# Decoder layer on one core: two written-out pipelines rolled into hardware loops, with waits moved onto semaphore increments

## The chip, the core and the metric

The kernel runs on one core of one Trainium2 chip. The core has five engines with a queue of instructions each: PE (TensorE, matmuls), DVE (VectorE), ACT (ScalarE), POOL (GpSimd, which also starts gathers) and SP (SyncE, which only starts DMAs). They meet through semaphores alone. The metric is the time of one execution in device microseconds; lower is better.

## The reference

One pre-norm decoder layer on x of 16 x 256 x 512, float32, in three residual parts:

```python
x = x + attn(layernorm(x))            # Q, K, V of 512; softmax of causal, of 4-token means, and of the 64 largest
x = x + xattn(layernorm(x), ctx, ctx, mask)   # x as 256 channels x 512 places, 8 heads of 32, relative bias in a window of 4
x = x + ffn(layernorm(x))             # below

q = (x @ Wq.T).reshape(b, n, 2, HEADS, DIM_KEY)
sim = einsum('pbnhd,hkpd->pbnhk', q, keys)      # 2 x 8 heads x 128 keys
scores, indices = the largest pair per head     # one row of 8192 for each head
gate = relu(scores)
hidden = x @ W_in.T
lin = einsum('bnd,bnhkd->bnhk', x, in_a[indices]) * gate
hidden = gelu(hidden + einsum('bnhk,bnhkd->bnd', lin, in_b[indices]))
lout = einsum('bnhk,bnhkd->bnhk', hidden, out_a[indices]) * gate
out = hidden @ W_out.T + einsum('bnhk,bnhkd->bnd', lout, out_b[indices])
```

## The kernel before, in words

`decoder_layer` (L1680) runs two passes, each a block in which every engine has its own program.

`attention_pass` (L58) does the self-attention and the cross-attention of the 16 batches. It is a software pipeline of rounds b = -1 to 17. A round has 32 steps s; in a round the first half of self-attention works on batch b + 1, the second half on batch b, cross-attention on r = b - 1 and its output on b - 2. The class `At` (L88) says at which step each piece stands, and that fixes the order of every engine. In a round PE makes 8 groups of scores (L566), turns 32 tiles of probabilities (L576), spreads the reciprocal sums (L582), weighs the values (L592) and does projections through the helper `product` (L544). DVE adds scores to `added` and takes the maximum (`top_score`, L1056), and finds the 64 largest by 16 pairs of a maximum and a replacement with a drain behind each (`take_top`, L992). ACT takes exponentials (L871) and empties PSUM (L877 and others). POOL builds `added` (`add_band`, L486). SP moves bands of relative scores through DRAM, and ACT starts copies that lay the expert tables side by side (L786).

`expert_pass` (L1145) does the last part in 32 rounds of 128 tokens. In a round PE computes the similarities of round r + 2 (L1382), the dense products (L1394, L1422) and two of the heads (L1404). DVE multiplies gathered rows with the tokens (`product_in`, L1564), takes the largest of each head (`largest`, L1515) and its index (`find`, L1520) for round r + 2, sums six heads into hid (`sum_in`, L1583), multiplies with the second gathered rows (`product_out`, L1593), gates (`gated`, L1558) and sums (`sum_out`, L1601; `finish`, L1620). POOL gathers 8 rows of 6 KB per token for each of in_rows and out_rows (L1338, L1347). Tokens come through a ring of 4 tiles.

Semaphores count up over the whole kernel, and each wait names a count worked out from the round: `a_job` and `t_job` number the uses of PSUM banks. `rounds` (L338 and L1259) calls the round function for every round in Python, so that the program holds all rounds one behind the other and all counts are constants. A wait written ahead of an instruction is carried by that instruction; only a second one stands as an instruction of its own, shown as EVENT_SEMAPHORE. `self_wait` (L31) is a drain of the engine. The functions accept a round that is not an int: `first_in_round` (L99) and the like then answer yes.

Of the kernel before, what the change touches and what calls it, by code (L numbers as in the profile page):

```python
# [57 lines left out]
def attention_pass(nc, w, x2_dram, x3_dram, rows_in, rows_out, rows_laid):  # L58
# [116 lines left out]
    with ExitStack() as ctx:  # L175
# [137 lines left out]
        x3_stored = sem("x3_stored")  # L313

# [23 lines left out]
        def rounds(round_):  # L338

            for b in range(-1, B + 2):  # L340
                round_(b, b % 2)
# [4 lines left out]
        def _(sp):  # L346
# [47 lines left out]
            def write_relative(b):  # L394

                sp.wait_ge(t_emptied, t_job(b, "REL")[1] + 1)
                for group in (GROUPS - 2, GROUPS - 1):
                    wait(sp, band_loaded[group % 2], band_count(b - 1, group))
                sp.dma_start(rel_scratch[0:P * ROW].rearrange("(p c) -> p c", c=ROW),
                             rel_pad[:].rearrange("p s w -> p (s w)")).then_inc(rel_written, 16)  # L400
                sp.wait_ge(rel_written, 16 * b + 16)

            def store(dram, tile, ready, stored, r, per_round=1):
                sp.wait_ge(ready, (r + 1) * per_round)
                sp.dma_start(dram[bass.ds(r * S, S), :].rearrange("(t p) n -> p t n", p=P),
# [22 lines left out]
            rounds(round_)  # L428
# [4 lines left out]
        def _(pool):  # L433
# [30 lines left out]
            def add_bo(b, p, t):  # L464

                if t == 0:
                    if isinstance(b, int) and b == 0:
                        pool.wait_ge(f_emptied, f_job("BO") + 1)
                    pool.wait_ge(xn_ready, b * TT + TT)
                nc.gpsimd.tensor_tensor(x_in[:, p, t, :], x_in[:, p, t, :], b_o[:], ALU.add).then_inc(xbo_ready, 1)  # L470

            def load_x(b, p):

                pool.wait_ge(a_emptied, a_job(b - 2, "ATT", TT - 1) + 1)
                pool.dma_start(x_in[:, p, :, :], w["x"][b].rearrange("(t p) n -> p t n", p=P)).then_inc(
                    x_loaded[p], 16)

            def load_c(b):
                pool.wait_ge(cv_done, b)
                pool.dma_start(c_in[:], w["ctx"][b].rearrange("(t p) n -> p t n", p=P)).then_inc(c_loaded, 16)  # L480

            def load_mask(b):
                wait(pool, mask_used, b)
                pool.dma_start(mask_in[:], w["mask"][b].partition_broadcast(P)).then_inc(mask_loaded, 16)

            def add_band(r, s, p):  # L486
# [8 lines left out]
                wait(pool, s_emptied, r * STEPS + s - 1)  # L495
                if g < 2 and group == 0:
# [41 lines left out]
            rounds(round_)  # L538

        @block.tensor  # L540
        def _(pe):
# [231 lines left out]
            rounds(round_)  # L773

        @block.scalar
        def _(act):
# [175 lines left out]
            rounds(round_)  # L952

        @block.vector
        def _(dve):
# [36 lines left out]
            def take_top(b, step):  # L992
# [735 lines left out]
```

## Time and profile before

| | us |
|---|---|
| median of 3 runs (lowest, highest) | 2674.92 (2672.92, 2675.58) |
| the profiled execution | 2672.92 |
| its span, first to last instruction | 2670.8 |
| PE busy | 2398.7 (90%) |
| DVE busy | 2056.3 (77%) |
| ACT busy | 1091.6 (41%) |
| POOL busy | 1085.2 (41%) |
| mean granted TensorE clock | 0.981 of 2.4 GHz |

An engine is busy while it executes; semaphore, register, branch and DMA-issuing instructions do not count. The shares are means over two passes with different limits: the attention pass ends at about 1450 us, a short preparation of weights follows to about 1560 us, and the rest is the expert pass.

### The profile page before, as it was taken

What the parts mean: (1) busy time and instruction counts of PE and PEld (TensorE: products, weight loads), DVE (VectorE), ACT (ScalarE), POOL (GpSimd) and SP (SyncE); (2) the same over time, 40 slices, a digit from 0 to 9 for tenths busy, and PEclk for the clock granted to TensorE, in tenths of its full rate; (3) what the DMA queues carried; (4) which work ended last, traced back from release to release, by engine and by line L of the source; (5) the groups of instructions that cost most, each with busy time, mean ns of one, the idle gap of its engine ahead of it and who ended that gap; (6) DMA issues with size and microseconds to landing.
All of it is one profiled execution on the core that took longest, in us unless ns stands there. A gap on an engine that the chain in (4) does not pass through costs nothing. (4 is left out here: it accounts for less than half of the span.)

```text
span 2670.8 us, 40492 instructions
## 1 busy us (share of the span) xinstructions
PE 2398.7 (90%) x12792; PEld 1319.9 (49%) x12792; DVE 2056.3 (77%) x5959; ACT 1091.6 (41%) x2559; POOL 1085.2 (41%) x1486
## 2 busy tenths in 40 slices
PE   6889999999999999999885989999999999999975
PEld 4455555555555555555553634444444444444432
DVE  1466776667766677666743179999999999999997
ACT  2266666666666666666664211111111111111110
POOL 1133332333323333233322145555555556555552
PEclk9999999999999999999998999999999999999997
DMA  3044454444544445544444889999999999999996
GB/s 107 13 125 118 127 152 150 134 118 128 153 149 133 119 127 153 149 133 119 125 144 150 292 324 383 384 384 384 387 386 390 383 383 388 382 385 380 384 374 247
DMA packets 303939, 630.83 MB, mean 236 GB/s; under 512 B 162800, under 2 KB 167920, under 8 KB 303728
## 3 DMA queue, kind: packets, MB, share of 16 engines
q0 software_dynamic: 79616, 423.66, 41.2%
q1 hardware_dynamic: 190320, 103.92, 13.6%
q10 hardware_dynamic: 33792, 100.67, 11.4%
q8 instruction: 104, 1.70, 0.3%
q14 instruction: 107, 0.88, 0.1%
HBM read 581.99 MB, written 146.80 MB: 273 GB/s over the span
## 5 line engine op out<-in xcount | busy, mean ns | idle before, releaser
L1061 DVE CUSTOM_DVE_ANT_0 scores<-s_bank,added 128x512 f32<-128x512 f32 x512 | 350.3, 687 | 228.0 <-PE s_bank L566 181.4
L1382 PE MATMUL l_bank<-fold,xn_tf 128*128 128x512 f32 x1024 | 452.1, 595 | 7.3 <-ACT xn_tf L1457 7.3
L1347 POOL DMA_INDIRECT out_rows<-rows_out,rows_now x256 | 313.9, 1226 | 313.1 <-DVE res L1617 235.2
L871 ACT ACTIVATE probs<-scores,nmx 128x512 f32<-128x512 f32 x512 | 373.0, 729 | 115.6 <-DVE nmx L1061 109.6
L504 POOL TENSOR_TENSOR added<-mask_add,band 128x136 f32<-128x136 f32 (+1 forms) x512 | 248.3, 487 | 336.0 <-DVE nmx L1061 334.8
L877 ACT COPY prob_t<-t_bank 128x512 f32<-128x512 f32 x512 | 299.2, 585 | 203.0 <-PE t_bank L576 202.4
L1338 POOL DMA_INDIRECT in_rows<-rows_in,rows_now x256 | 310.6, 1213 | 158.9 <-DVE hid L1589 91.4
L1470 ACT COPY sims<-l_bank 128x512 f32<-128x512 f32 x128 | 74.3, 581 | 619.2 <-PE l_bank L1382 609.0
L576 PEld LDWEIGHTS t_bank<-ident,probs 128*128 128x128 f32 x2048 | 233.9, 141 | 175.5 <-issue 119.5
L1382 PEld LDWEIGHTS l_bank<-fold,xn_tf 128*128 128x128 f32 x1024 | 195.1, 191 | 252.9 <-issue 244.9
L576 PE MATMUL t_bank<-ident,probs 128*128 128x128 f32 x2048 | 313.8, 280 | 5.8 <-ACT prob_t L877 3.4
L1597 DVE CUSTOM_DVE_ANT_0 out_rows<-out_rows,hid 128x1024 f32<-128x1024 f32 x256 | 306.6, 1217 | 2.2 <-ACT hid L1483 2.2
L1422 PE MATMUL out_ps<-w_out,hid_t 128*128 128x512 f32 x512 | 230.5, 603 | 10.5 <-ACT hid_t L1488 10.5
L1394 PE MATMUL hid_ps<-w_in,xn_kept 128*128 128x512 f32 x512 | 225.0, 592 | 1.5 <-DVE hid L1589 1.5
L503 POOL COPY added<-mask_add 128x128 f32<-128x128 f32 (+2 forms) x224 | 71.6, 320 | 333.8 <-DVE nmx L1061 326.9
L1589 DVE SCALAR_TENSOR_TENSOR hid<-in_rows,lin,hid 128x1024 f32<-128x1024 f32 x160 | 202.6, 1266 | 0.4
L566 PE MATMUL s_bank<-ck,cq 32*128 32x512 f32 x1024 | 147.9, 647 | 33.0 <-DVE nmx L1061 31.5
L1404 PE MATMUL hid_ps<-in_rows,diag 128*128 128x512 f32 x256 | 124.1, 629 | 51.2 <-ACT diag L1477 51.2
L1567 DVE CUSTOM_DVE_ANT_0 in_rows<-in_rows,xn_ring 128x512 f32<-128x512 f32 x256 | 161.3, 686 | 0.2 <-issue 0.2
L1394 PEld LDWEIGHTS hid_ps<-w_in,xn_kept 128*128 128x128 f32 x512 | 97.2, 190 | 124.5 <-issue 124.5
L1422 PEld LDWEIGHTS out_ps<-w_out,hid_t 128*128 128x128 f32 x512 | 95.5, 191 | 126.9 <-issue 108.6
L1516 DVE TENSOR_REDUCE top<-sims 128x4 f32<-128x512 f32 x128 | 86.0, 672 | 72.0 <-ACT sims L1470 68.9
(179 smaller groups left out, 3663.9 us busy)
## 6 DMA issues: line engine op xcount, KB each, us to landing
rows_in<-in_in_b_dram ACTq DMA_DIRECT2D x16, 2048.0 KB, 9.2
rows_out<-in_out_a_dram ACTq DMA_DIRECT2D x16, 2048.0 KB, 8.9
rows_in<-in_in_a_dram ACTq DMA_DIRECT2D x16, 1024.0 KB, 5.9
rows_out<-in_out_b_dram ACTq DMA_DIRECT2D x16, 1024.0 KB, 5.6
x_scratch<-x SPq DMA_DIRECT2D x32, 512.0 KB, 7.7
rel_scratch<-rel_pad SPq DMA_DIRECT2D x16, 640.0 KB, 3.0
band<-rel_scratch SPq DMA_DIRECT2D x512, 20.0 KB, 2.0
prob_scratch<-probs SPq DMA_DIRECT2D x512, 20.0 KB, 2.3
```

The lines of the kernel that those rows point to most:

```text
L504: nc.gpsimd.tensor_tensor(added[:, s % 2, lo:hi], mask[:, lo:hi], band[:, group % 2, g, lo - first:hi - first], ALU.add).then_inc(added_re ...
L576: ins = nc.tensor.transpose(bank[:, k * P:(k + 1) * P], src[:, k * P:(k + 1) * P], ident[:])
L871: nc.scalar.activation(prob_tile(s % PSLOTS), scores[:, s % 2, :], ACT.Exp, bias=nmx[:, s:s + 1], scale=-1.0, accum_out=lsum[:, s:s + 1]). ...
L877: nc.scalar.copy(prob_t[:, n // HPT % 2, n % HPT, :, :].rearrange("p k q -> p (k q)"), bank[:]).then_inc(t_emptied, 1)
L1061: nc.vector.tensor_tensor_reduce(out=scores[:, s % 2, :], in0=s_bank[s % HPT][:, 0:L], in1=added[:, s % 2, :], scale=-1.0, scalar=-NEG, op ...
L1338: nc.gpsimd.indirect_dma_start(in_rows[:, place_in(h, odd), :], None, rows_in, bass.IndirectOffsetOnAxis(rows_now[:, odd, h:h + 1], 0)).th ...
L1347: nc.gpsimd.indirect_dma_start(out_rows[:, h, :], None, rows_out, bass.IndirectOffsetOnAxis(rows_now[:, odd, h:h + 1], 0)).then_inc(out_lo ...
L1382: ins = nc.tensor.matmul(l_bank[c % 2][:], xn_t[:, k, :], fold[:, k, c * BANK:(c + 1) * BANK], start=(k == 0), stop=(k == KD - 1))
L1394: ins = nc.tensor.matmul(hid_ps[:, n * BANK:(n + 1) * BANK], xn_kept[:, k, :], w_in[:, k, n * BANK:(n + 1) * BANK], start=(k == 0), stop=F ...
L1422: ins = nc.tensor.matmul(out_ps[:], hid_t[:, k, :], w_out[:, k, :], start=(k == 0), stop=(k == KF - 1))
L1589: nc.vector.scalar_tensor_tensor(out=hid[:], in0=in_b[:, h, :], scalar=lin[:, h:h + 1], in1=hid_ps[:] if h == VE_HEADS[0] else hid[:], op0 ...
L1597: nc.vector.tensor_tensor_reduce(out=out_a[:, h, :], in0=out_a[:, h, :], in1=hid[:], scale=1.0, scalar=0.0, op0=ALU.mult, op1=ALU.add, acc ...
```

## The change

Both `rounds` and the loop of gathers take the engine and write only the first and last rounds in Python. The rounds between are one body in a hardware loop (`Fori`), entered with a register as round number: in the attention pass b = 2 to 13 as 6 turns of two rounds, in the expert pass r = 4 to 27 as 6 turns of four rounds, and for POOL's gathers r = 2 to 29 as 14 turns of two. Wait counts in a body are worked out from the register. And at 24 places in the round functions an increment of a new semaphore, `gate`, which nobody waits for, stands behind the waits; the waits ahead of it are carried by it and no more by the instruction that follows. It stands in the written-out rounds too.

```diff
-        def rounds(round_):
-            for b in range(-1, B + 2):
+        def rounds(round_, eng):
+            for b in (-1, 0, 1):
+                round_(b, b % 2)
+            with eng.Fori(1, B // 2 - 1) as i:
+                round_(2 * i, 0)
+                round_(2 * i + 1, 1)
+            for b in range(B - 2, B + 2):
                 round_(b, b % 2)
...
                 wait(dve, exp_done, r * STEPS + s - 1)
+                dve.sem_inc(gate, 1)
                 nc.vector.tensor_tensor_reduce(
                     out=scores[:, s % 2, :], in0=s_bank[s % HPT][:, 0:L], in1=added[:, s % 2, :],
...
-        def rounds(step):
-            for r in range(ROUNDS):
+        def rounds(step, eng):
+            for r in range(RING):
+                step(r, r)
+            with eng.Fori(1, ROUNDS // RING - 1) as i:
+                for j in range(RING):
+                    step(RING * i + j, j)
+            for r in range(ROUNDS - RING, ROUNDS):
                 step(r, r % RING)
...
+                    nc.gpsimd.sem_inc(gate, 1)
                     nc.gpsimd.indirect_dma_start(
                         out_rows[:, h, :], None, rows_out,
                         bass.IndirectOffsetOnAxis(rows_now[:, odd, h:h + 1], 0)).then_inc(out_loaded[h], 16)
...
-            for r in range(ROUNDS):
-                gathers(r, r % 2)
+            gathers(0, 0)
+            gathers(1, 1)
+            with pool.Fori(1, ROUNDS // 2 - 1) as pair:
+                gathers(2 * pair, 0)
+                gathers(2 * pair + 1, 1)
+            gathers(ROUNDS - 2, 0)
+            gathers(ROUNDS - 1, 1)
...
             def tops_known(r, c):
                 dve.wait_ge(topped, CHUNKS * r + c + 1)
+                dve.sem_inc(gate, 1)
...
                 dve.wait_ge(what, r * HEADS + last)
+                dve.sem_inc(gate, 1)
                 return nc.vector.tensor_tensor(used[:, some], used[:, some], gates[:, slot % 2, some], ALU.mult)
...
                     dve.wait_ge(in_b_used, r * len(VE_HEADS) + h)
+                dve.sem_inc(gate, 1)
                 nc.vector.scalar_tensor_tensor(out=hid[:], in0=in_b[:, h, :], scalar=lin[:, h:h + 1],
...
                 dve.wait_ge(out_loaded[h], 16 * r + 16)
+                dve.sem_inc(gate, 1)
                 nc.vector.tensor_tensor_reduce(out=out_a[:, h, :], in0=out_a[:, h, :], in1=hid[:],
...
                     dve.wait_ge(out_b_used, r * HEADS + h - 1)
+                dve.sem_inc(gate, 1)
                 base = out_ps if in_bank else (x_res if h == 0 else res)
```

The other increments stand in the same way behind the waits of `write_relative`, `store`, `keep_causal`, `add_bo`, `load_x`, `load_c`, `load_mask`, `add_band`, `take_top`, `invert`, `load_tokens`, `load_residual`, `gathers` and `sims_full`. Lines of the changed kernel are numbered some 18 higher in the attention pass and some 38 higher in the expert pass.

What is added in the built program, in numbers for one round: on DVE in the expert pass 6 stops before and 36 in the loop body, with 22 register instructions; on PE in the attention pass about 54 stops before, and in the body of two rounds 34 stops and 199 register instructions, many of which carry a wait. DVE executes some 600 instructions in the body of its expert loop.

DVE near the end of an expert round, where lout is gated and the next rows are picked, before (the names in brackets are the semaphores waited for ahead of the instruction; stops are not rows of their own):

```order
L1562 TENSOR_TENSOR lout<-lout,gates 128x5 [waits out_a_used]
L1542 TENSOR_SCALAR gates<-score 128x8 [waits scored,lout_gated]
L1545 TENSOR_SCALAR rows<-row_f 128x8 [waits rows_taken]
L1617 SCALAR_TENSOR_TENSOR out_ps<-out_rows,lout,out_ps 128x512 [waits out_filled,lout_gated]
L1617 SCALAR_TENSOR_TENSOR res<-out_rows,lout,res 128x512 [waits out_b_used]
```

The same place on DVE now, in the fourth round of the loop body:

```order
L1600 TENSOR_TENSOR lout<-lout,gates 128x5 [waits out_a_used]
L1705 REGISTER_ALU
L1579 TENSOR_SCALAR gates<-score 128x8 [waits scored,lout_gated]
L1582 TENSOR_SCALAR rows<-row_f 128x8 [waits rows_taken]
L1658 SCALAR_TENSOR_TENSOR out_ps<-out_rows,lout,out_ps 128x512 [waits lout_gated,out_filled]
L1658 SCALAR_TENSOR_TENSOR res<-out_rows,lout,res 128x512 [waits out_b_used]
L1654 REGISTER_ALU
```

No arithmetic has changed its place; register instructions stand between. Eight rows further a REGISTER_ALU and a COMPARE_AND_BRANCH of L1282 end the body.

PE at a group of scores in an attention round, before:

```order
L566 MATMUL s_bank<-ck,cq 128x512 [waits s_emptied]
L566 MATMUL s_bank<-ck,cq 128x512 x3
L576 MATMUL t_bank<-ident,probs 128x128 [waits exp_done,t_emptied]
L576 MATMUL t_bank<-ident,probs 128x128 x3
L592 MATMUL acc_bank<-prob_t,cv 32x128 [waits t_emptied,linv_kept]
L592 MATMUL acc_bank<-prob_t,cv 32x128 x15
```

The same group now, at the top of the loop body on PE (rows named ISA without tiles are several register computations in one instruction):

```order
L39 ISA [waits t_emptied]
L581 MATMUL s_bank<-ck,cq 128x512 [waits s_emptied]
L581 MATMUL s_bank<-ck,cq 128x512 x3
L39 ISA
L588 ISA [waits t_emptied]
L591 MATMUL t_bank<-ident,probs 128x128 [waits exp_done]
L591 MATMUL t_bank<-ident,probs 128x128 x3
L602 ISA
L603 REGISTER_ALU [waits linv_kept]
L607 MATMUL acc_bank<-prob_t,cv 32x128 [waits t_emptied]
L607 MATMUL acc_bank<-prob_t,cv 32x128 x15
```

The matmuls keep their order. One of the two waits of a group is now carried by the register instruction ahead of it.

## Rows read from the trace of the kernel before

**Rows 1.** The page: span, busy time of each engine, and DMA share in 40 slices.
```profile
span 2670.8 us, 40492 instructions
PE 2398.7 (90%) x12792; PEld 1319.9 (49%) x12792; DVE 2056.3 (77%) x5959; ACT 1091.6 (41%) x2559; POOL 1085.2 (41%) x1486
DMA  3044454444544445544444889999999999999996
```

**Rows 2.** Windows: attention stretch and expert stretch, busy time of each engine (instructions).
```profile
core 0: us, PE busy (x) PEld busy (x) DVE busy (x) ACT busy (x) POOL busy (x), PEclk, DMA share, GB/s
250.00:1250.00 1000.00, 922.86 (x7238) 579.82 (x7239) 705.03 (x2278) 654.22 (x1620) 330.15 (x696) 1.00 0.47 137
1700.00:2500.00 800.00, 757.31 (x1931) 340.18 (x1930) 796.84 (x2089) 139.14 (x253) 462.81 (x391) 1.00 0.98 385
```

**Rows 3.** Source L671, matmuls that run once in each attention round (nanoseconds; first and last start).
```profile
L671 PE MATMUL t_bank<-rel_k,cq x256: 196/279/300, 132.4 to 1364.6; 128*128 128x36 f32 x128
```

**Rows 4.** Waits of PE in the attention stretch: who waited for whom, total, times, longest.
```profile
PE s_bank L566 <- DVE nmx L1061: 15.4, 25, 1.0
PE a_bank L544 <- ACT g_t L803: 12.7, 12, 1.1
PE acc_bank L582 <- DVE linv_wide L1073: 12.1, 12, 1.0
...
PE a_bank L544 <- ACT mix_t L839: 2.9, 12, 0.2
```

**Rows 5.** Groups by line, DVE, expert stretch: xcount, busy, mean ns, idle before.
```profile
L1589 DVE SCALAR_TENSOR_TENSOR hid<-in_rows,lin,hid 128x1024 f32<-128x1024 f32 x115 | 145.5, 1265 | 0.0
```

**Rows 6.** Timeline of DVE, one expert round: start, duration, instruction.
```profile
2014.51 1.27 DVE L1589 SCALAR_TENSOR_TENSOR hid<-in_rows,lin,hid_ps 128x1024 f32<-128x1024 f32 x1
2015.70 0.08 DVE L1521 MATCH_VALUE_LOAD place<-top,sims 128x8 f32 x1
...
2015.97 1.26 DVE L1589 SCALAR_TENSOR_TENSOR hid<-in_rows,lin,hid 128x1024 f32<-128x1024 f32 x1
...
2024.37 0.66 DVE L1516 TENSOR_REDUCE top<-sims 128x4 f32<-128x512 f32 x1
2025.06 0.09 DVE L1521 MATCH_VALUE_LOAD place<-top,sims 128x8 f32 x1
...
2040.61 0.75 DVE L1617 SCALAR_TENSOR_TENSOR out_ps<-out_rows,lout,out_ps 128x512 f32<-128x512 f32 x1
2041.39 0.69 DVE L1622 TENSOR_TENSOR res<-out_ps,res 128x512 f32<-128x512 f32 x1
...
2049.33 1.27 DVE L1589 SCALAR_TENSOR_TENSOR hid<-in_rows,lin,hid_ps 128x1024 f32<-128x1024 f32 x1
```

**Rows 7.** Timeline of DVE, attention round, two instructions with a drain between them.
```profile
704.08 0.42 DVE L998 MAX8 best<-left 128x8 f32<-128x256 f32 x1
704.58 0.09 DVE L1003 MATCH_VALUE_LOAD left<-best,left 128x8 f32 x1
```

**Rows 8.** Source views: stops and a register move in engine queues, nanoseconds min/median/max.
```profile
L39 PEldq EVENT_SEMAPHORE  x268: 51/51/568, 15.9 to 2652.1; - x134
L39 DVEq EVENT_SEMAPHORE  x586: 21/50/1408, 149.5 to 2655.7; - x196
L460 POOLq MOVE  x32: 29/29/35, 63.0 to 1258.0; - x32
```

**Rows 9.** The page, DMA queues: packets, MB, share of 16 engines.
```profile
q8 instruction: 104, 1.70, 0.3%
q14 instruction: 107, 0.88, 0.1%
```

**Rows 10.** DMA issues: size, median us from issue to landing.
```profile
b_q<-in_attn_bq_dram SPq DMA_DIRECT2D x1, 2.0 KB, 1.7
xn_ring<-x_scratch SPq DMA_DIRECT2D x32, 256.0 KB, 7.4
```

More of the change, by code:

```diff
@@ L313, in attention_pass @@
         x3_stored = sem("x3_stored")
+        gate = sem("gate")
         weights = [(w_q, w["attn_Wq"]), (w_k, w["attn_Wk"]), (w_v, w["attn_Wv"]), (w_o, w["attn_Wo"]),
@@ L398, in write_relative @@
                     wait(sp, band_loaded[group % 2], band_count(b - 1, group))
+                sp.sem_inc(gate, 1)
                 sp.dma_start(rel_scratch[0:P * ROW].rearrange("(p c) -> p c", c=ROW),
@@ L426, in round_ @@
                     near_back(r)
-            rounds(round_)
+            rounds(round_, sp)
             sp.wait_ge(x2_stored, B * 16)
@@ L479, in load_c @@
                 pool.wait_ge(cv_done, b)
+                nc.gpsimd.sem_inc(gate, 1)
                 pool.dma_start(c_in[:], w["ctx"][b].rearrange("(t p) n -> p t n", p=P)).then_inc(c_loaded, 16)
@@ L483, in load_mask @@
                 wait(pool, mask_used, b)
+                nc.gpsimd.sem_inc(gate, 1)
                 pool.dma_start(mask_in[:], w["mask"][b].partition_broadcast(P)).then_inc(mask_loaded, 16)
@@ L495, in add_band @@
                 wait(pool, s_emptied, r * STEPS + s - 1)
+                nc.gpsimd.sem_inc(gate, 1)
                 if g < 2 and group == 0:
@@ L537, in _ @@
             nc.gpsimd.memset(probs[:], 0.0).then_inc(probs_zeroed, 1)
-            rounds(round_)
+            rounds(round_, pool)
         @block.tensor
@@ L772, in _ @@
             fold_scores()
-            rounds(round_)
+            rounds(round_, pe)
         @block.scalar
@@ L951, in _ @@
             act.wait_ge(f_emptied, f_job("U") + 1)
-            rounds(round_)
+            rounds(round_, act)
         @block.vector
@@ L1141, in _ @@
             dve.wait_ge(f_emptied, f_job("U") + 1)
-            rounds(round_)
+            rounds(round_, dve)
 def expert_pass(nc, w, x2_dram, x3_dram, out, rows_in, rows_out, rows_laid):
@@ L1249, in expert_pass @@
         res_stored = sem("res_stored")
+        gate = sem("gate_f")
         def nothing_after(r, ahead):
@@ L1285, in load_tokens @@
                 wait(sp, in_a_used, (r - RING + 1) * HEADS)
+                sp.sem_inc(gate, 1)
                 sp.dma_start(xn[:, slot, :], tokens(x3_dram, r)).then_inc(xn_loaded[slot], 16)
@@ L1290, in load_residual @@
                 wait(sp, res_ready, r)
+                sp.sem_inc(gate, 1)
                 sp.dma_start(x_res[:], tokens(x2_dram, r)).then_inc(xres_loaded, 16)
@@ L1316, in _ @@
                 load_tokens(r, r)
-            rounds(step)
+            rounds(step, sp)
             sp.wait_ge(res_stored, 16 * ROUNDS)
@@ L1337, in gathers @@
                         wait(pool, in_b_used, (r - 1) * len(VE_HEADS) + n - len(PE_HEADS) + 1)
+                    nc.gpsimd.sem_inc(gate, 1)
                     nc.gpsimd.indirect_dma_start(
@@ L1346, in gathers @@
                     wait(pool, out_b_used, (r - 1) * HEADS + h + 1)
+                    nc.gpsimd.sem_inc(gate, 1)
                     nc.gpsimd.indirect_dma_start(
@@ L1444, in _ @@
             turn_tokens(2, 2)
-            rounds(step)
+            rounds(step, pe)
         @block.scalar
@@ L1510, in _ @@
             take_tokens(2)
-            rounds(step)
+            rounds(step, act)
         @block.vector
@@ L1588, in sum_in @@
                     dve.wait_ge(in_b_used, r * len(VE_HEADS) + h)
+                dve.sem_inc(gate, 1)
                 nc.vector.scalar_tensor_tensor(out=hid[:], in0=in_b[:, h, :], scalar=lin[:, h:h + 1],
@@ L1596, in product_out @@
                 dve.wait_ge(out_loaded[h], 16 * r + 16)
+                dve.sem_inc(gate, 1)
                 nc.vector.tensor_tensor_reduce(out=out_a[:, h, :], in0=out_a[:, h, :], in1=hid[:],
@@ L1614, in sum_out @@
                     dve.wait_ge(out_b_used, r * HEADS + h - 1)
+                dve.sem_inc(gate, 1)
                 base = out_ps if in_bank else (x_res if h == 0 else res)
@@ L1676, in _ @@
             self_wait(dve)
-            rounds(step)
+            rounds(step, dve)
 def decoder_layer(nc, w, out):
```

6 lines of the change are left out of this document (added).

## Prediction, made blind

> **What bounds the kernel now.** I read the page first. The span is 2670.8 us, and the row of DMA shares shows two stages: 3 to 5 tenths, then 9 tenths from slice 25 on [rows 1]. Those are the attention pass and the expert pass, so I read one window in each.
>
> Attention, 250 to 1250 us: PE is busy 922.9 of 1000 us, DVE 705.0, ACT 654.2 and POOL 330.2 [rows 2]. A matmul group that runs once per round starts first at 132.4 and last at 1364.6, 15 rounds later, so a round takes 1232.2 / 15 = 82.1 us [rows 3]. The window holds 12.2 rounds. PE is idle 77.1 us in it, 6.3 us a round. The waits that the profile names there are ten groups with 145 waits, 12 a round, led by waits for DVE and ACT [rows 4]. So PE bounds this stage, with many short handshakes between it and engines that have a third of their time free.
>
> Expert, 1700 to 2500 us: DVE is busy 796.8 of 800 us [rows 2]. The first accumulation of hid starts at 2014.51 and again at 2049.33, so a round takes 34.82 us, and that group has no idle time before it [rows 5, 6]. The DMA engines are 98% busy too, yet DVE never waits for a gather. DVE alone sets the time; whatever is put into its chain is added to the span.
>
> **The change, part by part.** No arithmetic and no transfer of data changes; 16 rounds of attention with their lead-in (b from -1 to 17) stay written out at b = -1, 0, 1 and 14 to 17 and become a loop of 6 turns over b = 2 to 13. The 32 expert rounds stay written out at 0 to 3 and 28 to 31 and become 6 turns of four rounds. Three things are added: stops (an increment of gate that carries a wait formerly carried by the compute instruction), register arithmetic for wait counts, and 5 taken branches in each loop on each engine.
>
> (A) Stops on DVE in the expert pass. They stand in written-out rounds too. There are about 30 a round, but nearly all wait for something that was finished an instruction earlier. The hid chain shows it: each accumulation waits for the one before, and between them stands an index search, which starts at 2015.70, so that the next accumulation starts at 2015.97, 0.19 us after the earlier one ended at 2015.78 [rows 6]. A stop fits in there. It shows only where an instruction waits for the one directly ahead. A wait inside the instruction costs 0.03 us there: 2024.37 + 0.66 to 2025.06, and 2040.61 + 0.75 to 2041.39 [rows 6]. Before does not show the new form, but it shows a sequencer stop between two DVE instructions: a drain, from 704.08 + 0.42 to 704.58, 0.08 us [rows 7]. The difference is 0.05 us. I count three such places a round (the index searches behind the first and the last largest, and the gating of lout): 3 x 0.05 x 32 = 4.8 us. Bounds: 0 if the instruction queue swallows them, 30 x 0.05 x 32 = 48 us if every stop shows. Less than 0 is excluded, since every operand is ready as late as before. I take 4.8, since a neighbour covers the rest; if that cover fails on the five gaps of the hid chain alone, 8 us come on top.
>
> (B) DVE's back edges in the expert pass. Before has no loop, so only bounds can be given. Instructions come in by DMA: 104 packets with 1.70 MB, and 107 with 0.88 MB [rows 9]; 40492 instructions [rows 1] in 2.58 MB is 64 bytes each. The loop body of DVE is some 600 instructions as executed, 38 KB, nearly five packets of 8.2 KB, and its start may have to be fetched again. The nearest prices are the landing of a small transfer, 1.7 us, and of one that starts in the busy expert pass, 7.4 us [rows 10]. The last two instructions ahead of the branch, 0.75 and 0.69 us [rows 6], are in the queue meanwhile and cover about 1.4 us. One branch costs between 0 and 6.0 us. I take 2.0, nearer to the small transfer, since a packet goes to one DMA engine while the token load spreads over all: 5 x 2.0 = 10 us, bounds 0 and 30.
>
> (C) Handshakes in the attention loop. On PE, stops and register instructions go from about 54 to about 116 a round (233 in the built body of two rounds). One that carries a wait holds back the matmuls behind it. A stop on PE takes 51 ns, a register move on POOL 29 ns [rows 8]. If all 62 added ones showed, that would be 62 x 0.051 = 3.2 us a round, 38 us over 12 rounds; if PE's queue hides them all, 0. I expect them where PE already waits for another engine, 12 times a round [rows 4]: one more step on PE and one on the engine waited for, 0.1 us together, so 12 x 0.1 x 12 = 14 us. DVE gets about 50 more such instructions a round, 50 x 0.05 = 2.5 us; its 295 idle us of 1000 [rows 2] cover that, and without them it would be 30 us over the loop. ACT's register arithmetic stands ahead of waits and is covered the same way. POOL's stops precede additions that fill a third of its time. The DMA issues from SP, POOL and ACT keep their order; behind them are transfers with microseconds of room.
>
> (D) Back edges in the attention pass. PE's instruction packets come at 1.70 MB / 104 = 16.3 KB [rows 9]; its share of 0.3% of 16 engines over the span is 128 us, or 1.2 us a packet. With the 1.7 us of a small landing a refill costs 2.9 us, less about 1 us of matmuls in the queue: 2 us x 5 = 10 us, bounds 0 and 30. The other engines turn back at nearly the same moment, so their refills overlap with it.
>
> The Trainium skill bears on B and D. Runtime: NRT & Kernel Launch, section Instruction fetch mechanics, says that a taken branch whose target lies outside the two pages held stalls until a DMA has brought the page. By that rule each of the ten edges costs a DMA, which is what B and D assume. It gives pages of 16 KiB; rows 9 agree for one queue (16.3 KB) and not for the other (8.2 KB). Advanced Engine Details and Errata, section Control Flow Timing, gives a compare-and-branch about 108 ns: with that alone B and D would be an estimated 1 us together and the sum 20 us instead of 39.
>
> Sum: 4.8 + 10 + 14 + 10 = 39 us on a span of 2670.8 us. The profiled run took 2672.92 us, 2.1 above its span, and the median of the runs is 2674.92, 2.0 above that. So 2674.9 + 39 = 2714 us.
>
> **Rivals.**
> Everything hides. PE's and DVE's queues swallow stops and branches, and only A remains. For it: DVE and ACT have a third of their time free in attention, and a stop takes 21 to 51 ns. Against it: in the expert pass DVE has no free time at all. 2675 + 2 to 6, so 2679 us. It decides where no block of instructions is fetched twice.
>
> Register instructions are dear. One that carries a wait cannot be passed, and each is executed by the sequencer before the next matmul or DVE instruction is queued, at 0.1 us rather than 0.03 to 0.05. Attention: 62 x 0.1 x 12 = 74 us. Expert: about 22 register instructions and 30 stops a round, of which ten show at 0.1 us: 32 us. With the back edges 20 us: 2675 + 126 = 2801 us; half of that gives 2740, where this meets my forecast's upper side. For it: no row of before has a register computation on PE or DVE. Against: the moves that are shown are short.
>
> Faster. The written-out program brings in 2.58 MB of instructions; a loop body that stays in the instruction memory needs no new packets. The packets take 0.3% + 0.1% of the 16 engines [rows 9], 10.7 us of the span, and they compete with gathers at 98% load. If each of those microseconds stood on the path and the stops were hidden, the time would be 2664 us. It decides in the expert pass, and only if DVE waits for gathers there; it does not [rows 5], so I give it little.
>
> The change does what it says: the same rounds run in the same order. There is no rival in that.
>
> **How the numbers follow.** My case, 0.62: 2714 us, its own range 2690 to 2745. Everything hides, 0.12: 2679. Register instructions dear, 0.22: 2745 to 2801. Faster, 0.04: 2664. The range that should hold the time 8 times in 10 runs from 2682 to 2780: it leaves out the faster case, most of the hidden one and the top of the dear one. 0.2% is 5.3 us, what a measurement of this kernel can tell from no change. Slower by more: my case, the dear one and a part of the hidden one, 0.89. Within 0.2%: 0.07. Faster: 0.04.
>
> **What would show each step right or wrong.** A: gaps of about 0.08 us on DVE behind a largest and ahead of the gating of lout, and an expert round of 34.97 us instead of 34.82; rounds much longer than 35.2 us would mean stops that nothing covers. B: one gap of 1 to 4 us on DVE at the first instruction of every fourth expert round, and none elsewhere. C: attention rounds in the loop about 1.2 us longer than 82.1, the written-out rounds hardly; PE's wait rows with the same names and longer totals. If written-out rounds grow as much as looped ones, it is the stops and not the registers. D: a gap on PE of about 2 us every second round. I am wrong in kind if rounds in the loop are as long as before, or if the added time lies in waits for a DMA of data.

## The result, and the profile after

The changed kernel takes 2765.15 us (median), the kernel before 2675.25 in the same comparison: ratio 1.0333, 95% interval 1.0307 to 1.0358. That is 90 us slower. The forecast was 39 us slower: the direction was right and the time lies in the wide range (2682 to 2780), but the size was less than half of what came, and the main case's own range (up to 2745) missed.

The page, with the queues that bring instructions, and the two windows that answer to [rows 1, 2, 9] (the expert window begins 30 us later, since the stage begins 40 us later):

```profile
span 2765.9 us, 47489 instructions
PE 2422.7 (88%) x12792; PEld 1328.5 (48%) x12792; DVE 2073.4 (75%) x5959; ACT 1093.5 (40%) x2559; POOL 1009.2 (36%) x1486
q8 instruction: 102, 1.67, 0.3%
q14 instruction: 156, 1.28, 0.1%
...
250.00:1250.00 1000.00, 899.38 (x7007) 563.18 (x7006) 687.98 (x2197) 632.59 (x1567) 317.20 (x673) 1.00 0.46 133
1730.00:2530.00 800.00, 721.58 (x1805) 323.17 (x1804) 752.85 (x1961) 130.03 (x237) 383.23 (x370) 0.97 0.93 360
```

DVE, which had 3 us of idle time in 800 of the expert pass, now has 47. Two source rows tell the stages apart; the first answers to [rows 3]:

```profile
L686 PE MATMUL t_bank<-rel_k,cq x256: 196/279/300, 134.5 to 1407.3; 128*128 128x36 f32 x128
L1628 DVE SCALAR_TENSOR_TENSOR hid<-in_rows,lin,hid_ps x32: 1268/1271/1282, 1602.2 to 2737.8; 128x1024 f32<-128x1024 f32 x32
```

Attention, 15 rounds: 1272.8 us instead of 1232.2, so 40.6 more. Expert pass, from the first to the last accumulation of hid: 1135.6 instead of 1081.3 us (1561.8 to 2643.1 before), so 54.3 more. Together that is 94.9 of the 95.1 us between the two spans. Both stages are slower, and each in two ways, which the starts of the same two groups show round by round:

| | before | after, plain round | after, round behind a back edge |
|---|---|---|---|
| attention | 83.3 to 83.7 | 84.8 to 85.2 in the loop | 87.7, 88.7, 87.4, 87.8, 88.7 |
| expert | 34.82 | 35.36, in the loop and outside | 44.13, 44.31, 41.50, 43.25, 42.00 |

So the five back edges cost 7.7 us each in the expert pass (38.4 in all) and 3.1 each in attention (15), and what every round pays is 16 us and 25 us. These are numbers of one execution: in the profiled executions of `e11_pe_flat` and `e16_act_pad40` to `e18_act_pad120` below, whose DVE runs the same expert loop, the five edges cost 34 to 35 us.

**A back edge on DVE.** Timeline of DVE and of PE (start, duration, idle before), then the source row of the loop on both queues:

```profile
1876.96 0.69 DVE L1663 TENSOR_TENSOR res<-out_ps,res 128x512 f32<-128x512 f32 x1
1884.09 0.69 DVE L1605 CUSTOM_DVE_ANT_0 in_rows<-in_rows,xn_ring 128x512 f32<-128x512 f32 x1 [6.44 <-issue]
...
1886.99 6.71 PE L1439 MATMUL hid_ps<-in_rows,diag 128*128 128x512 f32 x8 [7.99 <-ACT diag L1512]
...
1893.84 1.28 DVE L1628 SCALAR_TENSOR_TENSOR hid<-in_rows,lin,hid_ps 128x1024 f32<-128x1024 f32 x1 [2.22 <-issue]
...
1924.60 3.70 PE L1439 MATMUL hid_ps<-in_rows,diag 128*128 128x512 f32 x8 [1.39 <-ACT diag L1512]
...
L1282 ACTq COMPARE_BRANCH  x1: 59/59/59, 1861.4 to 1861.4; - x1
L1282 ACTq FUSED_REGOPS  x1: 50/50/50, 1861.6 to 1861.6; - x1
L1282 PEldq COMPARE_BRANCH  x1: 251/251/251, 1861.7 to 1861.7; - x1
L1282 DVEq COMPARE_BRANCH  x1: 63/63/63, 1877.0 to 1877.0; - x1
L1282 DVEq FUSED_REGOPS  x1: 128/128/128, 1883.7 to 1883.7; - x1
```

The branch itself is short. DVE's queue then does nothing for 6.7 us, until the first register instruction of the next turn. The five first gaps are 6.44, 6.79, 4.82, 5.71 and 5.80 us. A second gap follows at the first accumulation of hid: 2.22, 2.02, 1.21, 2.02 and 0.70 us. It is PE's: PE waits 8 us for what DVE should have produced, and then needs 6.71 us for eight matmuls that take 3.70 in a plain round. Over the five edges PE waits 6.4 to 8.4 us and the eight matmuls take 5.2 to 6.7. Sum of both gaps: 37.7 of the 38.4 us. ACT and PE go on at once in this stage.

**The clock in that stretch**, and the share of the DMA engines (the two numbers ahead of the GB/s), in three windows: behind an attention edge, in DVE's gap, and behind it:

```profile
396.00:399.00 3.00, 0.87 (x6) 0.32 (x8) 0.14 (x1) 0.78 (x3) 1.29 (x4) 1.00 0.22 38
1877.00:1884.00 7.00, 2.00 (x5) 0.57 (x3) 0.65 (x1) 0.00 (x0) 4.86 (x7) 0.92 1.00 399
1884.00:1894.00 10.00, 7.00 (x10) 2.94 (x11) 7.61 (x29) 1.16 (x3) 0.32 (x1) 0.55 1.00 408
```

**A stop on DVE**, two places of a plain expert round [rows 6]:

```profile
2089.46 0.66 DVE L1551 TENSOR_REDUCE top<-sims 128x4 f32<-128x512 f32 x1
2090.27 0.09 DVE L1556 MATCH_VALUE_LOAD place<-top,sims 128x8 f32 x1
...
2102.70 0.08 DVE L1637 DVE_READ_ACCUMULATOR2_ANT lout<- 128x1 f32 x1
2102.93 0.17 DVE L1600 TENSOR_TENSOR lout<-lout,gates 128x5 f32<-128x5 f32 x1
```

From the end of the largest (2090.12) to the search 0.15 us, before 0.03; from the last sum of lout to its gating 0.15, before 0.04 (2037.49 + 0.09 to 2037.61). Each is 0.11 longer.

**Waits of PE** in 250 to 1250 us, answering to [rows 4] (total, times, longest):

```profile
PE s_bank L581 <- DVE nmx L1078: 25.3, 35, 0.9
PE acc_bank L597 <- DVE linv_wide L1091: 16.9, 20, 1.3
PE a_bank L559 <- ACT g_t L818: 10.6, 11, 1.0
PE s_bank L581 <- issue: 10.3, 5, 2.2
```

The two waits for DVE grew by 9.9 and 4.8 us, that for ACT did not. The new wait for "issue" is PE's own back edge, five times 2.06 us.

### The profile page after: what moved, and what is told of

It reads as the page before. It is cut to its first block and busy times, and to the rows that moved or that the text cites. A ratio compares the mean times of both kernels' runs of the same rounds, so it can differ in the third digit from the quotient of the medians.

```text
span 2765.9 us, 47489 instructions
## 1 busy us (share of the span) xinstructions
PE 2422.7 (88%) x12792; PEld 1328.5 (48%) x12792; DVE 2073.4 (75%) x5959; ACT 1093.5 (40%) x2559; POOL 1009.2 (36%) x1486
## 3 DMA queue, kind: packets, MB, share of 16 engines
q0 software_dynamic: 79616, 423.66, 40.1%
## 5 line engine op out<-in xcount | busy, mean ns | idle before, releaser
L1377 POOL DMA_INDIRECT out_rows<-rows_out,rows_now x256 | 259.4, 1013 | 375.5 <-DVE res L1658 303.1
L1367 POOL DMA_INDIRECT in_rows<-rows_in,rows_now x256 | 292.7, 1143 | 223.1 <-DVE hid L1628 133.3
L1439 PE MATMUL hid_ps<-in_rows,diag 128*128 128x512 f32 x256 | 135.1, 676 | 94.7 <-ACT diag L1512 94.7
L607 PE MATMUL acc_bank<-prob_t,cv 128*32 128x128 f32 x4096 | 142.2, 281 | 0.7 <-ACT linv_t L897 0.7
```

The source lines that it names most:

```text
L1367: nc.gpsimd.indirect_dma_start(in_rows[:, place_in(h, odd), :], None, rows_in, bass.IndirectOffsetOnAxis(rows_now[:, odd, h:h + 1], 0)).th ...
L1377: nc.gpsimd.indirect_dma_start(out_rows[:, h, :], None, rows_out, bass.IndirectOffsetOnAxis(rows_now[:, odd, h:h + 1], 0)).then_inc(out_lo ...
L1439: ins = nc.tensor.matmul(hid_ps[:, n * BANK:(n + 1) * BANK], diag[:, i, :], in_b[:, place_in(h, odd), n * BANK:(n + 1) * BANK], start=Fals ...
```

## Experiments

The plain and edge rounds named below are read as in the table above. An edge round is one that begins behind a taken branch of a loop.

**Stops without a loop.** All 24 stops in the written-out kernel (only `sem_inc` lines of the diff, with constants in the waits).

> The kernel before with all 24 stops of the change and no loop: every wait count is a constant, no register arithmetic, no branch. Theory S (the slower plain rounds are the stops alone, 0.10 to 0.15 us at each of about five places in an expert round): expert rounds of 35.36 us as in the changed kernel, attention rounds of 84.8 us against 83.3 before, and a time of 2675 + 17 (expert) + 25 (attention) = 2717 us. Rival R (it is the register arithmetic in front of the waits, or the loop itself): expert rounds of 34.82 to 34.97, attention rounds of 83.3, time 2675 to 2685.

Measured: 2709.69 us, 1.0121 (1.0101 to 1.0140). Expert rounds 35.34, attention rounds 84.2 to 84.7. Theory S holds: the whole 0.5 us of a plain expert round is stops, without any register. In attention they make 17.5 us (135.0 to 1384.7, 1249.7 for 15 rounds), so 7 to 8 us of the 25 are left for the loop's registers.

**Stops of DVE alone.** The same, with the stops of POOL and SP removed.

> The kernel before, written out, with the nine stops of the change on DVE alone; those of POOL and SP are left off. Theory V (the attention pass pays for DVE's stops, because PE waits for DVE's nmx and linv_wide): attention rounds of 84.3 us and expert rounds of 35.34 us as with all 24 stops, time 2705 to 2712. Rival O (attention pays for POOL's stops in front of the additions that DVE waits for): attention rounds back at 83.3, expert rounds still 35.34, time 2688 to 2693.

Measured: 2709.80 us, 1.0133 (1.0110 to 1.0156); attention rounds 84.2 to 84.7, expert rounds 35.29. Theory V: the stops at nine places of one engine's program do all of it in attention; those of POOL and SP cost 0.05 us an expert round.

**One stop alone,** that ahead of the score rows:

```diff
                 wait(dve, exp_done, r * STEPS + s - 1)
+                dve.sem_inc(gate, 1)
                 nc.vector.tensor_tensor_reduce(
                     out=scores[:, s % 2, :], ...
```

> The kernel before, written out, with one stop alone: that of DVE ahead of the 32 score rows of an attention round. The expert pass is as before (rounds of 34.82 us). With all nine stops of DVE an attention round took 84.3 us instead of 83.3. Theory W (PE waits for the score rows' nmx, so this one stop makes most of it): attention rounds of 83.9 to 84.3 us, time 2685 to 2692. Rival X (it is the two others, ahead of the reciprocals and of the largest scores): attention rounds of 83.3 to 83.6, time 2675 to 2681.

Measured: 2691.68 us, 1.0065 (1.0042 to 1.0087); attention rounds 84.2 to 84.6, expert rounds 34.82. Its waits of PE, same window:

```profile
PE s_bank L567 <- DVE nmx L1063: 21.5, 36, 1.0
PE acc_bank L583 <- DVE linv_wide L1075: 16.2, 24, 1.2
PE t_bank L545 <- ACT ck L828: 12.1, 12, 1.3
```

Theory W: PE waits for nmx 36 times instead of 25. DVE is idle 30% of the time there, but this instruction is on the way from PE to PE, 32 times a round, and idle time elsewhere does not pay for it.

**Each stop of DVE twice** (`dve.sem_inc(gate, 1)` written two times).

> The kernel before, written out, with all stops, and on DVE each stop issued twice, the second without a wait of its own. Theory H (the 0.11 us at a place is the handover: the wait is answered in the sequencer and only then the next instruction is sent; an added increment that waits for nothing costs only its own 0.02 to 0.05 us): expert rounds of 35.45 to 35.6 us, time 2710 to 2725. Rival I (each such instruction costs 0.11 us at these places, whatever it does): expert rounds of 35.85 us, time 2735 to 2745.

Measured: 2747.25 us, 1.0264 (1.0240 to 1.0287); most expert rounds 35.85, some 36.0 to 37.2, attention rounds 85.4 to 86.1. At the same search:

```profile
2083.16 0.67 DVE L1539 TENSOR_REDUCE top<-sims 128x4 f32<-128x512 f32 x1
2084.07 0.09 DVE L1544 MATCH_VALUE_LOAD place<-top,sims 128x8 f32 x1 [0.24 <-DVE top L1539]
```

My theory H fell, rival I holds: 0.03, 0.15, 0.24 us with no stop, one and two. A stop costs 0.09 to 0.12 us where its successor is waited for, though its record is 21 ns long, and whether or not it carries the wait.

**Fewer back edges.** 2 turns of 6 attention rounds and 2 of 12 expert rounds.

> The changed kernel with longer loop bodies: attention 2 turns of 6 rounds and expert 2 turns of 12 rounds, so one back edge in each instead of five; rounds written out, stops and registers as in the changed kernel, POOL's own gather loop unchanged. Theory E (a fixed price for each back edge, about 3.1 us in attention and 7.7 us in the expert pass): 4 x 3.1 + 4 x 7.7 = 43 us less, 2722 us. Rival L (the loop costs in all its rounds, the long ones are only where it shows): within 10 us of 2765.

Measured: 2724.94 us, 1.0182 (1.0165 to 1.0199); one long round in each stage, 87.9 and 42.73, all others as in the changed kernel. Theory E: each back edge has its own price. It also lengthened PE's body in the expert pass from 717 to 2143 instructions (counted in the traces from branch to branch), and there PE's branch, before 0.2 us, took 6.2:

```profile
L1282 PEldq COMPARE_BRANCH  x1: 6177/6177/6177, 2133.8 to 2133.8; - x1
L1282 PEldq FUSED_REGOPS  x1: 55/55/55, 2140.0 to 2140.0; - x1
```

**DVE alone written out in the expert pass.**

> The changed kernel with DVE alone written out in the expert pass; PE, ACT, SP and POOL keep their loops there, and all engines theirs in attention. Theory V2 (the long expert rounds are DVE's own back edges; those of the others hide): all expert rounds 35.35 us, time 2765 - 38 = 2727 us. Rival P (the other engines' back edges, PE's above all, hold DVE too): long rounds of 37 to 40 us stay, time 2735 to 2755.

Measured: 2726.47 us, 1.0185 (1.0160 to 1.0210); all rounds of the pass 35.34 to 35.40. Theory V2: the long rounds are DVE's edges alone.

**Half the load on the DMA engines.**

```diff
-                    nc.gpsimd.indirect_dma_start(
...
+                    if isinstance(r, int):
+                        nc.gpsimd.indirect_dma_start(
...
+                    else:
+                        pool.dma_start(out_rows[:, h, 0:16], rows_out[0:P, 0:16]).then_inc(out_loaded[h], 16)
```

In the loop this kernel leaves out the gathers of out_rows, so it multiplies with rows of an earlier round and its output is not the layer's; it serves for the timing alone.

> The changed kernel, in which inside POOL's loop the eight gathers of out_rows of a round are replaced by eight small transfers of 64 bytes a partition, so that their data stays that of round 1; all else runs as it did. The DMA engines carry about half. Theory D (DVE's restart after a back edge takes 5.0 to 7.0 us because the instruction packet stands in line behind gathers at 98% load, against 2.8 us in the attention pass at under 15%): restart of 2.8 to 4 us, an edge costs 3 to 4 us, time about 2745. Rival F (the price is that of DVE's loop body, whatever the load): restart stays at 5 to 7 us, time 2765.

One execution, 2740.86 us. The share of the DMA engines is 0.58 in 1730 to 2530 us, and nothing else in the loop was changed. Edge rounds take 38.9 to 40.1 us instead of 41.5 to 44.3. DVE goes on 2.78 to 2.88 us behind all five branches:

```profile
L1282 DVEq COMPARE_BRANCH  x1: 63/63/63, 1872.3 to 1872.3; - x1
L1282 DVEq FUSED_REGOPS  x1: 128/128/128, 1875.1 to 1875.1; - x1
...
1872.17 0.69 DVE L1666 TENSOR_TENSOR res<-out_ps,res 128x512 f32<-128x512 f32 x1
1875.49 0.69 DVE L1608 CUSTOM_DVE_ANT_0 in_rows<-in_rows,xn_ring 128x512 f32<-128x512 f32 x1 [2.64 <-issue]
```

Theory D: the same fetch takes 2.8 us with the DMA engines at 0.58 or less, as behind the attention edges, and 5.0 to 7.0 at 0.98. The trace's DMA packets say where the time goes. In both kernels an 8 KB instruction packet begins 1.8 to 1.9 us before DVE's queue goes on. From the branch to that packet it is 1.0 to 1.1 us at all five edges here, and 3.2 to 5.2 us in the full kernel, so the load acts on the time before the packet begins. That the packet stands in line behind gathers is the reading that fits; no run shows the line itself. DVE's second gap stays in this kernel, 0.8 to 2.0 us.

**PE kept busy behind the edge.** Extra matmuls into out_ps, which the next product overwrites, ahead of `heads_in` in the first round of a turn.

> The changed kernel with 14 extra matmuls (6.0 us at full clock, their result is overwritten) on PE in the first round of each turn of the expert loop, at the place where PE otherwise waits 6.4 to 8.4 us for DVE behind the back edge. Theory K (the second gap of 0.7 to 2.2 us on DVE at the first hid accumulation comes from PE's clock, which the trace shows at 0.50 after that wait, so that hid_ps takes 5.2 to 6.7 us instead of 3.7): hid_ps takes 3.7 us, the second gap goes, the five long rounds are 0.7 to 2.2 us shorter each (41.5 to 44.3 become 40.3 to 42.2), and the first turn, which has no back edge ahead of it, is up to 4.6 us longer; time 2758 to 2765. Rival M (the second gap is DVE's next instruction packet): it stays at 0.7 to 2.2 us, the long rounds stay at 41.5 to 44.3, time 2765 to 2770.

Measured: 2788.54 us, 1.0413 (1.0383 to 1.0443), outside what either theory gave. Each call became two instructions, some 12 us in all; PE was the late one in all six turns (44.87 to 44.92 us). It decides nothing. With half of them:

> As the run before with extra matmuls on PE behind the back edge, but half of them: there each of the 14 had become two instructions, 12.0 us in all, and PE itself came too late. Now 6.0 us (14 instructions of 0.43 us), less than the 6.4 to 8.4 us that PE waits for DVE. Theory K (PE's clock after that wait makes hid_ps late, and that is the second gap of DVE): hid_ps takes 3.7 us in the five rounds behind an edge, their second gap of 0.7 to 2.2 us goes, they take 40.3 to 42.2 us instead of 41.5 to 44.3; the first turn is up to 4 us longer than 35.36; time 2757 to 2765. Rival M (the second gap is DVE's next instruction packet): it stays at 0.7 to 2.2 us and the rounds at 41.5 to 44.3, time 2765 to 2770.

Measured: 2763.28 us, 1.0327 (1.0302 to 1.0352). Rounds behind an edge 41.37, 40.74, 40.66, 41.07 and 40.74; the first turn, without an edge, 38.88.

```profile
1882.20 6.17 PE L1467 MATMUL out_ps<-fold,xn_tf 128*128 128x512 f32 x14
1889.91 3.69 PE L1439 MATMUL hid_ps<-in_rows,diag 128*128 128x512 f32 x8 [1.54 <-ACT diag L1516]
...
1894.45 1.28 DVE L1632 SCALAR_TENSOR_TENSOR hid<-in_rows,lin,hid_ps 128x1024 f32<-128x1024 f32 x1
```

Theory K: with PE at work the clock stays at 1.00, hid_ps takes 3.69 us, and DVE's second gap is gone in all five rounds. So that gap was the lower clock level, 1.2 instead of 2.4 GHz, after PE had stood still for 6.4 to 8.4 us. The whole kernel is no faster for it beyond the noise (2763.28 against 2765.15 us), since the first turn, which has no edge ahead of it, pays 3.5 us.

**The edge moved behind the eight products.**

```diff
-            rounds(step, dve)
...
+            products_in(RING, 0)
+            with dve.Fori(1, ROUNDS // RING - 1) as i:
+                for j in range(RING):
+                    rest(RING * i + j, j)
+                    products_in(RING * i + j + 1, (j + 1) % RING)
...
```

> The changed kernel with DVE's loop of the expert pass turned by one step: the first eight products of a round stand ahead of the back edge instead of behind it. Same instructions in the same order. Theory Q (the branch is reached while DVE still has some 2 to 3 us of products in its queue, and the gated weights that PE waits for have already gone out, so PE does not fall idle and its clock stays at 1.00): the gap after the branch shrinks from 4.8 to 6.8 us to 2 to 4 us, the second gap of 0.7 to 2.2 us at the first hid accumulation goes, an edge costs 3 to 4 us instead of 7.7, and the time is 2765 - 5 x 4 = 2745 us. Rival N (DVE's sequencer is never more than one instruction ahead): the gap stays at 4.8 to 6.8 us, only the second gap of 0.7 to 2.2 goes, 2757 us.

Measured: 2758.50 us, 1.0311 (1.0294 to 1.0328). The first gap is 2.8 to 3.3 us and PE is not starved ahead of hid_ps (its eight matmuls take 3.7 us), as Q says; but a second gap of 2.4 to 2.7 us stands ahead of hid, and an edge costs 5.8 us. The total is rival N's, its reason is not. With half the DMA load as well, by the same edit as above and with the same rows left out:

> The kernel with DVE's expert loop turned by one step, and inside POOL's loop the eight gathers of out_rows of a round replaced by small transfers of 64 bytes a partition, so that their data stays that of round 1. Turned, under full load, it had two gaps behind an edge, 2.8 to 3.3 us and 2.4 to 2.7 us, the second where an instruction packet came 1.9 us ahead of DVE's next instruction. Theory S2 (both gaps are instruction packets that stand in line behind gathers): with half the load the first falls below 1 us (2.8 us less the 2.9 us of products in the queue) and the second below 1 us too, expert rounds behind an edge take under 37 us instead of 40.7 to 41.5. Rival T2 (the second gap is something else in the round): it stays at 2.4 us or more, rounds of 37.5 or more.

One execution, 2750.05 us; rounds behind an edge 38.3 to 39.5, so 3.9 us an edge. The two gaps behind the first edge:

```profile
1887.37 0.69 DVE L1554 TENSOR_REDUCE top<-sims 128x4 f32<-128x512 f32 x1 [0.22 <-issue]
1893.76 1.28 DVE L1631 SCALAR_TENSOR_TENSOR hid<-in_rows,lin,hid_ps 128x1024 f32<-128x1024 f32 x1 [3.83 <-issue]
```

The first gap falls to 0.22, 0.46, 0.36, 1.63 and 0.25 us, in four of five as S2 says: the products in the queue cover a fetch of 2.8 us. The second stays, 3.83, 2.47, 3.39, 2.47 and 3.58 us, and the rounds are rival T2's. In both kernels an instruction packet begins 1.8 to 1.9 us before DVE goes on (1891.76 here), so it is a second packet, but half the load does not shorten it; what sets its time stays open. In the changed kernel that second packet comes while the eight products are in the queue, so it does not show. So in either order of the loop the queue covers one of the two.

**Which engine pays in attention.** One engine after another written out there:

> The changed kernel with PE alone written out in the attention pass; DVE, ACT, POOL and SP keep their loops there, and all engines theirs in the expert pass. Looped attention rounds take 0.6 us more than written-out ones with stops (84.9 against 84.3), and those behind a back edge 3.0 us more again. Theory Y (both are PE's: its register arithmetic and its packet of 3.5 to 3.8 us): rounds of 84.3 and, behind an edge, below 85.5, time 2765 - 12 x 0.6 - 5 x 2.5 = 2745 us. Rival Z (the other engines' edges of 2.6 to 3.0 us follow each other with PE's and hold the chain as well): rounds behind an edge stay at 86.5 to 88.7, time 2755 to 2762.

> The changed kernel with DVE alone written out in the attention pass; all others as in the changed kernel. Theory Y (PE's edge and registers make the loop's price in attention): rounds stay at 84.9 and behind an edge at 87 to 88.7, time 2762 to 2766. Rival Z (DVE's edge of 2.8 us and its registers on the way to nmx add their part): plain rounds of 84.3 to 84.6 and behind an edge 85.5 to 87, time 2750 to 2758.

> The changed kernel with PE and DVE written out in the attention pass; ACT, POOL and SP keep their loops. With DVE alone written out, plain rounds were 84.3 us and those behind a back edge 86.0 to 88.0, 1.7 to 3.7 above. Theory PD (what is left is PE's packet of 3.3 to 3.8 us): rounds behind an edge fall to 84.2 to 84.7. Rival AC (it is ACT's edge of 2.4 to 2.8 us, which PE and DVE then wait for): they stay at 86 or above.

> The changed kernel with ACT and DVE written out in the attention pass; PE, POOL and SP keep their loops. Theory PD (PE's packet): rounds behind an edge stay at 86 us or above. Rival AC (ACT's edge): they fall to 84.2 to 84.7.

| written out | time, us | plain round in the loop | behind an edge, mean |
|---|---|---|---|
| none | 2765.15 | 84.8 to 85.2 | 88.1 |
| PE | 2770.62, ratio 1.0343 (1.0320 to 1.0367) | 84.9 | 87.9 |
| DVE | 2765.86, ratio 1.0337 (1.0317 to 1.0356) | 84.2 to 84.7 | 86.5 |
| PE and DVE | 2756.61, one execution | 84.3 to 84.8 | 85.0 |
| ACT and DVE | 2764.43, one execution | 84.2 to 84.7 | 86.7 |

Theory Y fell for the plain rounds: their 0.5 to 0.6 us of register work is DVE's, not PE's. At the edge PE (3.3 to 3.9 us in its branch) and DVE (2.8 us) both hold the chain. The mean edge round lies 3.1 us above the plain ones with all loops, 3.0 without PE's, 2.1 without DVE's and 0.5 without both. ACT's edge does not count: without it and DVE's it is 2.2. The rounds bear out rival Z, and theory PD nearly: it gave 84.2 to 84.7 without both. Both times that rival Z gave were too low (2755 to 2762 and 2750 to 2758). The totals say less, since they also move with the expert edges, whose gaps vary by 2 us from one to the next, and since the kernels with DVE written out in attention had single expert rounds of 35.7 us, whose cause was not looked for.

**How long a body may be.** ACT's expert body has 87 instructions; in three kernels it got idle increments.

> The changed kernel; ACT alone gets 40 increments that nothing waits for at the end of each round of the expert loop, so that its loop body has 247 instructions instead of 87 (15.8 KB at 64 bytes). In the changed kernel ACT goes on 0.02 us after its branch there, with 87, and 2.6 us in the attention pass, with 504; DVE (600) takes 5.0 to 7.0 us. Theory G (a branch back costs a fetch only where the body has outgrown what the engine holds, and ACT holds more than 247): ACT goes on in under 0.2 us. Rival J (ACT's short restart comes from waiting nowhere near a packet's end, or it holds less): 4 us or more.

> The same with 80 increments in each round, 407 instructions in the body (26 KB), in the middle between 247 and the 504 that cost a fetch in the attention pass. Theory G gives either under 0.2 us (ACT holds this much) or 4 to 7 us behind the branch (it does not), and nothing between; I expect under 0.2 us. Rival J2 (the restart grows with the length of the body): 2 to 3.5 us.

> The same with 120 increments in each round, 567 instructions in the body (36 KB), nearly DVE's 600. Theory G: ACT needs 4 to 7 us behind each branch, as DVE does. Rival J (the stall is DVE's own and depends on what DVE does): ACT goes on in under 0.2 us.

One execution each, 2765.74, 2768.07 and 2767.02 us, since ACT has time there. ACT goes on 0.23 to 0.27 us behind its branch with 247 instructions, 4.1 to 5.3 us with 407, 2.5 to 4.5 us with 567. In the attention pass of the changed kernel POOL's body of 289 instructions goes on in 0.3 us, and PE's of 2650 stands 3.5 to 3.8 us in its branch.

```profile
L1283 ACTq COMPARE_BRANCH  x1: 59/59/59, 1867.3 to 1867.3; - x1
L1283 ACTq FUSED_REGOPS  x1: 50/50/50, 1867.6 to 1867.6; - x1
...
L1283 ACTq COMPARE_BRANCH  x1: 59/59/59, 1870.6 to 1870.6; - x1
L1283 ACTq FUSED_REGOPS  x1: 50/50/50, 1875.9 to 1875.9; - x1
```

The first pair is of 247 instructions, the second of 407. Theory G holds in kind (a fetch or none, and not longer with the body), but I had expected 407 to fit, and with 567 it took less than the 4 to 7 us that the theory gave. Where between 247 and 407 ACT's limit lies was not tried.

No kernel tried beats the one before.

## Why the prediction was wrong in size

What bounds each stage was right: DVE in the expert pass, PE through its handshakes in attention. All four terms exist, and all four were too small.

**B, DVE's back edges, 10 forecast, 38.4 measured: the largest miss.** The step that failed is the price of one branch. That the start of the body is fetched again was right. I took 2.0 us, near the landing of a small transfer, 1.7 us, and gave 6.0 as the top end. The fetch takes 5.0 to 7.0 us at 98% load, 2.8 with the load halved, so the reason given for the low end, that a packet needs one DMA engine only, did not carry it. The queue covered 0.6 us of it and not 1.4: the branch ran at 1877.0 us, when the last addition had just begun (1876.96). And I priced only DVE's own gap. PE starves behind it, its clock falls, and DVE pays 0.7 to 2.2 us a second time. The sign named for it, one gap of 1 to 4 us, was wrong on both counts: two gaps, the first 4.8 to 6.8.

PE's price could have been read before the change. In the last rounds of the kernel before, PE stands still for 11.3 us, and the same eight matmuls then take 6.6 us at a granted clock of 0.50:

```profile
2602.23 6.60 PE L1404 MATMUL hid_ps<-in_rows,diag 128*128 128x512 f32 x8 [11.34 <-ACT diag L1477]
```

**A, stops in the expert pass, 4.8 forecast, 16 measured.** The three places were right, and the hid chain hid its five stops as said. The price of 0.05 us was taken from a drain; a stop costs 0.11. And two more places show: the picking of the rows with the first sum behind it (+0.15 us) and the start of the next round (+0.05). That is 3 x 0.11 + 0.20 = 0.53 us a round, and an expert round of 35.36 us instead of the 34.97 named as the sign.

**C, handshakes in attention, 14 forecast, 25 measured, and the wrong cause.** I put the cost on PE's added register instructions and expected written-out rounds hardly to grow. They grew by 1.0 us: stops make 17.5 us, and 16.5 of them come with one stop of DVE alone, ahead of the score rows (134.1 to 1382.8, 1248.7 us for 15 rounds). The step that failed is "its 295 idle us of 1000 [rows 2] cover that". Only 7 to 8 us are register work, on DVE too. The 82.1 us read as a round before are too low as well: that mean takes in a short first and last round, and the rounds between start 83.3 to 83.7 us apart. The sum does not hang on it.

**D, back edges in attention, 10 forecast, 15 measured.** PE's own gap is 5 x 2.06 us, as taken. The step "their refills overlap with it" failed in part: DVE's edge comes 1.6 us after PE's, and of the 3.1 us that an edge costs 1.0 goes when DVE's is taken away, nearly all with PE's and DVE's.

The rival of dear register instructions (2740 to 2801) covers the measured time, but not its reason: of 90 us only 7 to 8 are register work. The faster rival is out: instruction packets became more (104 and 107 before, 102 and 156 after), because each turn brings the body in again.

The Trainium skill, Runtime: NRT & Kernel Launch, section Instruction fetch mechanics, says that a taken branch out of the pages held waits for a DMA. The trace agrees: at all five expert edges an instruction packet begins 1.8 to 1.9 us before DVE goes on. The same section gives PE a larger instruction memory, 2048 instructions against 512 for most engines. PE agrees: 717 instructions cost 0.2 us, 2143 cost 6.2. ACT does not agree with 512, since 407 were fetched again and 247 not; the measurement decides.

## What to carry to other kernels

Before rolling a pipeline into a hardware loop, count each engine's instructions in the body: what does not fit is fetched at every turn. Here that cost DVE 2.8 us at a DMA share of 0.58 or less and 5 to 7 us at 0.98, plus whatever starved meanwhile. Make long bodies with few turns (here one edge in each stage instead of five saved 40 us) or bodies that fit (here 289 instructions on POOL and 717 on PE did). A wait moved onto an instruction of its own cost about 0.1 us here wherever another engine or the next instruction waited for what follows. A stage average of idle time says nothing about that: ask whether the instruction stands on the handshake.

## What was unexpected of the hardware

- A semaphore increment with one wait on DVE is recorded with 21 ns and costs 0.09 to 0.12 us where the next instruction is waited for; the second of two costs as much as the first.
- The branch and the register instructions of a loop take 0.04 to 0.16 us each in DVE's and ACT's records. The restart behind a taken branch was under 0.6 us or a fetch of 2.4 to 7.0 us in all kernels, with nothing between.
- Behind a taken branch of DVE a second packet is fetched late as well, 2.4 to 3.8 us of gap where nothing covers it, and half the DMA load did not shorten it.
- Eight us in which PE stands still, in the middle of a stage at full clock, let it go on at 1.2 GHz: eight matmuls in 6.71 instead of 3.70 us.
